# One projection phase, other load and setup orders, written-out ScalarE and VectorE programs and another order of TensorE products in a gated linear-attention kernel

### What is the reference?

```python
xn = _layernorm(x)
x  = x + attn(xn) + ffn(xn)          # ffn: bf16 -> float8_e4m3 -> 512x512 product -> bf16 + bias

# attn
q, k, v = silu(x @ Wq), silu(x @ Wk), silu(x @ Wv)
log_f = log_sigmoid(x @ Wf1 @ Wf2)
gamma = -sigmoid(x @ Wg)
k = l2norm(k); a = k * gamma
def step(S, inp):
    qt, kt, vt, at, gft = inp
    bs1 = einsum('bhk,bhkv->bhv', kt, S)
    S1 = S + at[..., :, None] * bs1[..., None, :]
    S2 = exp(gft)[..., None] * S1
    bs2 = einsum('bhk,bhkv->bhv', kt, S2)
    S3 = S2 + at[..., :, None] * bs2[..., None, :] + kt[..., :, None] * vt[..., None, :]
    o = einsum('bhk,bhkv->bhv', qt, S3)
    return S3, o
out = stack([z, z, o], axis=2).reshape(B, 3 * N, H, HD)[:, -N:]
out = out * sigmoid(x @ Wo1 @ Wo2)
out = layernorm(out) * ln_w @ Wout
```

### What was edited?

- One phase of `project` over all four quarters. TensorE, ScalarE, VectorE and the stores loop over the quarters without q and then over those with it.
- x is loaded first, and every weight has a semaphore of its own, waited for where it is first used. The FP8 preparation of the kernel weights comes after the first block's rows are normalised.
- The state stage's setup comes in two parts: GpSimd makes the identity first and frees the start, then the rest (`late`); VectorE clears five of the tiles.
- ScalarE's and VectorE's programs of the state stage are written out for all 18 items; TensorE's, SyncE's and GpSimd's stay loops.
- On ScalarE the five operations of `exponents` stand behind the steps 0, 1, 2, 5 and 6 of a pass, and the copies of `read_products` behind 13, 14 and 15; before, each set stood together.
- TensorE's tables change: Y products 4, 4, 4, 4 (before 6, 5, 5), products 3, 3, 2 twice (before 2, 2, 2, 2 and 3, 3, 2), and the wide identity product of the maps gets a step to itself, with the rest as 4, 4 (before together with three of 3, 3, 2).
- The gate rows that `finish` needs are loaded during the state stage.

```diff
@@ -124,11 +134,10 @@
                 run(nc, sems, ctx, *args)
             sems.clear(nc)
 
-        for has_q, q0, q1 in ((False, 0, 2), (True, 2, NQ)):
-            phase(project, consts, scratch, x_r, out_r, Wq_d, Wk_d, Wv_d, Wf1_d, Wf2_d, Wg_d, Wo1_d,
-                  kern_d, sin_d, sk_d, bias_d, has_q, q0, q1)
+        phase(project, consts, scratch, x_r, out_r, Wq_d, Wk_d, Wv_d, Wf1_d, Wf2_d, Wg_d, Wo1_d,
+              kern_d, sin_d, sk_d, bias_d)
         weights = {m: top.enter_context(nc.sbuf_tensor(f"w_{m}", shape, F32)) for m, shape in dict(
-            wout=(P, KD, D), wo2=(HD, D), lnw=(P, KD)).items()}
+            wout=(P, KD, D), wo2=(HD, D), lnw=(P, KD), g1=(HD, T)).items()}
         phase(chunks, consts, scratch, weights, Wo2_d, lnw_d, Wout_d)
...
@@ -259,21 +269,23 @@
     dve_steps = sem("dve_steps")
     act_norm, dve_norm = sem("act_norm_steps"), sem("dve_norm_steps")
     kern_steps = sem("kernel_steps")
-    turns = q1 - q0
+    turns = NQ
 
     def in_turns(eng, turn):
 
-        with eng.Fori(0, turns - 1) as i:
-            turn(i, False)
-        turn(turns - 1, True)
+        with eng.Fori(0, Q0) as i:
+            turn(i, False, False)
+        with eng.Fori(Q0, turns - 1) as i:
+            turn(i, True, False)
+        turn(turns - 1, True, True)
...
+            def weights(dst, src, arrived):
+                sp.dma_start(dst, src.rearrange("(k p) n -> p k n", p=P)).then_inc(arrived, 16)
+
             def load_block(i, s):
                 n = i * NB + s
 
                 sp.wait_ge(yo_ready.sem, n * NT + 1)
                 settle(sp, passed_sp)
-                row = (i * NB + (q0 * NB + s)) * BT
+                row = (i * NB + s) * BT
                 sp.dma_start(x[:, s % 2, :, :],
                              x_r[bass.ds(row, BT), :].rearrange("(j p) d -> p j d", p=P)).then_inc(x_in[s % 2], 16)
 
-            def turn(i, last):
+            def turn(i, has_q, last):
                 for s in range(NB):
                     if s + 1 < NB:
                         load_block(i, s + 1)
                     elif not last:
                         load_block(i + 1, 0)
-                    store_block(sp, i, s)
+                    store_block(sp, i, s, has_q)
 
             load_block(0, 0)
+            for c, s in ((0, sin_d), (1, sk_d)):
+                sp.dma_start(scal[:, c:c + 1], s.rearrange("(a n) -> a n", a=1).to_broadcast([P, 1])).then_inc(scales_in, 16)
+            sp.dma_start(scal[:, 2:3], sin_d.rearrange("(a n) -> a n", a=1).to_broadcast([P, 1])).then_inc(scales_in, 16)
+            weights(wsm[:, :, 0:HD], Wf1_d, small_in)
+            weights(wsm[:, :, HD:G0], Wo1_d, small_in)
+            weights(wsm[:, :, G0:G0 + H], Wg_d, small_in)
+            sp.dma_start(wf2[:], Wf2_d).then_inc(small_in, 16)
+            weights(kraw[:], kern_d, kern_in)
+            weights(wk[:], Wk_d, wk_in)
+            weights(wv[:], Wv_d, wv_in)
+            sp.dma_start(bias[:], bias_d.rearrange("(a n) -> a n", a=1).to_broadcast([P, D])).then_inc(bias_in, 16)
+            weights(wq[:], Wq_d, wq_in)
             in_turns(sp, turn)
             sp.wait_ge(stored_y, 16 * turns * NB + 1)
             sp.wait_ge(stored_g, 16 * turns * NB + 1)
-            for sm in (stored_k, stored_a, stored_v, stored_lf) + ((stored_q,) if has_q else ()):
...
@@ -474,23 +500,15 @@
                 dve.wait_ge(kern_steps, ns[0] + 1)
 
             dve.sem_inc(dve_free.sem, 3)
-            dve.wait_ge(loaded, NLOAD * 16 + 1)
             slink(dve.memset(nscale[:], NBIAS))
             slink(dve.memset(g9[:], 0.0))
             slink(dve.memset(keep[:], 1.0))
             slink(dve.memset(keep[:, :, 0:1], 0.0))
+            dve.wait_ge(scales_in, 3 * 16 + 1)
             slink(dve.reciprocal(rsc[:, 0:1], scal[:, 0:1]))
             slink(dve.reciprocal(rsc[:, 1:2], scal[:, 1:2]))
             slink(dve.tensor_tensor(osc[:], scal[:, 0:1], scal[:, 1:2], ALU.mult))
             dve.sem_inc(setup, 1)
-            wtmp = vq[:]
-            slink(dve.tensor_scalar(wtmp, kraw[:], rsc[:, 1:2], None, ALU.mult))
-            slink(dve.tensor_scalar(cq[:].bitcast(U32), wtmp.bitcast(U32), EXP_BITS, None, ALU.bitwise_and))
-            slink(dve.tensor_scalar(cq[:], cq[:], FP8_MIN, FP8_MAGIC, ALU.max, ALU.mult))
-            slink(dve.tensor_tensor(wtmp, wtmp, cq[:], ALU.add))
-            slink(dve.tensor_tensor(kq[:], wtmp, cq[:], ALU.subtract))
-            dve.sem_inc(kern_ready, 1)
-
             def statistics(n, i, s):
 
                 ch = Chain(dve, dve_norm, n, NT + NT + 1 + 4)
...
@@ -580,22 +598,29 @@
                     ch.end()
 
             rows(0, 0, statistics(0, 0, 0))
+            dve.wait_ge(kern_in, 16 + 1)
+            wtmp = vq[:]
+            slink(dve.tensor_scalar(wtmp, kraw[:], rsc[:, 1:2], None, ALU.mult))
+            slink(dve.tensor_scalar(cq[:].bitcast(U32), wtmp.bitcast(U32), EXP_BITS, None, ALU.bitwise_and))
+            slink(dve.tensor_scalar(cq[:], cq[:], FP8_MIN, FP8_MAGIC, ALU.max, ALU.mult))
+            slink(dve.tensor_tensor(wtmp, wtmp, cq[:], ALU.add))
+            slink(dve.tensor_tensor(kq[:], wtmp, cq[:], ALU.subtract))
+            dve.sem_inc(kern_ready, 1)
             in_turns(dve, turn)
...
@@ -616,13 +641,17 @@
                                                     start=(kd == 0), stop=(kd == KD - 1))
                         return last
 
+                    if s == 0:
+                        pe.wait_ge(small_in, 4 * 16 + 1)
                     product(bank_a(), lambda kd: wsm[:, kd, :], G0 + H).then_inc(act_psum.sem, 1)
-                    pe.wait_ge(act_free.sem, act_free.at(n, KD + 1 + 3) + 1)
+                    pe.wait_ge(act_free.sem, act_free.at(n, KD + 1 + 3, has_q) + 1)
                     for g in range(NG):
                         ps = bank_d()
                         nc.tensor.matmul(ps[:], wf2[:, g * P:(g + 1) * P], f1, start=True, stop=True)\
                           .then_inc(dve_psum.sem, 1)
-                    for w in (wk, wv) + ((wq,) if has_q else ()):
+                    for w, arrived in ((wk, wk_in), (wv, wv_in)) + (((wq, wq_in),) if has_q else ()):
+                        if s == 0:
+                            pe.wait_ge(arrived, 16 + 1)
                         for g in range(NG):
                             product(bank_a(), lambda kd: w[:, kd, g * P:(g + 1) * P], P).then_inc(act_psum.sem, 1)
                     pe.wait_ge(k_sq.sem, k_sq.at(n, 1) + 1)
...
+                    assert ja[0] == J and jd[0] == JD
+
+            with pe.Fori(0, Q0) as i:
+                turn(i, False)
+            with pe.Fori(Q0, turns) as i:
+                turn(i, True)
 
...
         body(ITEMS + 1, True, False, False, True, True, None)
+        last()
+
+    def run_written_out(body, last):
+
+        for i in range(ITEMS + 2):
+            make = i < ITEMS
+            body(i, i >= NOQ, make, 1 <= i <= ITEMS, i >= 2, i >= NOQ + 2, i + 1 >= NOQ if i + 1 < ITEMS else None)
         last()
...
@@ -893,7 +936,14 @@
                 ins.then_inc(pool_setup, 1)
                 pool.wait_ge(pool_setup, n[0] + 1)
 
-            for t in (lqx, rr[1], vm, tl, rec, gq, mb, ysb, scur, eye):
+            link(pool.memset(eye[:], 0.0))
+            for h in range(HG):
+                r = slice(h * HD, (h + 1) * HD)
+
+                link(pool.affine_select(out=eye[r, 0:HD], in_=eye[r, 0:HD], compare_op=ALU.not_equal, fill=1.0, base=0,
+                                        pattern=[[-1, HD]], channel_multiplier=1))
+            pool.sem_inc(setup, 1)
+            for t in (tl, mb, ysb, scur):
                 link(pool.memset(t[:], 0.0))
             for t in (lmask, qmask, cmask):
...
@@ -968,26 +1016,35 @@
                 yw = RWQ
 
                 def exponents(i, p):
+
                     j = i * NP + p
                     b = p % 2
                     act.wait_ge(span_ready, j + 1 + 1)
                     act.wait_ge(rows_ready, j + 1)
                     act.activation(en[:, b], dm[:, b], ACT.Exp, scale=-1.0)
+                    yield
                     act.activation(dm[:, b], dm[:, b], ACT.Exp)
+                    yield
                     act.activation(ff[:, b], src[:, p % NB, GO:QO], ACT.Exp)
+                    yield
                     act.activation(he[:, b], he[:, b], ACT.Exp).then_inc(exps, 1)
+                    yield
                     act.activation(vm[:, b, :, 1], src[:, p % NB, VO:GO], ACT.Copy).then_inc(vm_ready, 1)
+                    yield
 
                 def read_products(p):
                     us = slice(p * PU, (p + 1) * PU)
                     b = p % 2
                     act.wait_ge(prods, i * NP + p + 1 + 1)
                     act.activation(dst[:, us, :].rearrange("p (a r) m -> p a r m", r=RB), dslot[:, :, :, 0:MI], ACT.Copy)
+                    yield
                     if has_q:
                         act.wait_ge(aq_free, (i - NOQ) * NP + p + 1)
```

(156 more changed lines are left out.)

41 lines of the change are left out of this document (19 added, 22 removed).

### Where does the old version spend its time?

The page is one execution under the profiler, slowest core; times in us unless marked ns, Lnnn a source line. Parts: engine busy times, 40 slices in busy tenths (PEclk is TensorE's granted clock), DMA queues, the critical chain, the costliest instruction groups (busy, mean ns, idle before and its releaser), DMA issues. The chain is left out here.

```text
span 4192.4 us, 219440 instructions
## 1 busy us (share of the span) xinstructions
PE 3433.3 (82%) x96308; PEld 2390.0 (57%) x96308; DVE 2426.0 (58%) x4281; ACT 1900.9 (45%) x4641; POOL 650.8 (16%) x326
## 2 busy tenths in 40 slices
PE   5999669999543888888888888888888888887868
PEld 2443234444243667666777667667667676766633
DVE  3555334444278766866867867768677686740024
ACT  3655445555222444444444444445454455533334
POOL 2667526465500000000000000000000000000000
PEclk9999789999766999999999999989898899966768
DMA  2333413333253545445545545546554465522233
GB/s 67 117 124 114 135 61 111 112 111 105 83 189 118 186 167 187 174 168 187 184 168 183 178 160 186 170 152 193 160 189 148 149 202 161 177 82 66 82 82 100
DMA packets 338393, 596.40 MB, mean 142 GB/s; under 512 B 95555, under 2 KB 181487, under 8 KB 338085
## 3 DMA queue, kind: packets, MB, share of 16 engines
q1 hardware_dynamic: 333321, 586.63, 42.6%
q10 hardware_dynamic: 4796, 6.71, 0.5%
HBM read 282.51 MB, written 277.17 MB: 134 GB/s over the span
## 5 line engine op out<-in xcount | busy, mean ns | idle before, releaser
L1237 PE MATMUL c_psP<-c_scur,c_mb 64*32 64x64 f32 (+1 forms) x16512 | 795.2, 216 | 252.4 <-ACT c_scur L958 159.4
L958 ACT ACTIVATE c_scur<-c_psP 128x64 f32<-128x64 f32 x2047 | 452.1, 221 | 1212.1 <-PE c_psP L1242 590.9
L1237 PEld LDWEIGHTS c_psP<-c_scur,c_mb 64*32 64x32 f32 x16512 | 534.1, 112 | 400.7 <-issue 286.7
L1262 PE MATMUL c_psD<-c_lqx,c_rr 32*32 32x48 f32 x16384 | 462.6, 219 | 180.1 <-DVEq L1142 167.1
L1262 PEld LDWEIGHTS c_psD<-c_lqx,c_rr 32*32 32x32 f32 x16384 | 347.2, 113 | 248.8 <-issue 197.3
L1295 PEld LDWEIGHTS c_psM<-c_ysb,c_ld 32*64 32x64 f32 x16384 | 371.8, 144 | 140.5 <-issue 72.5
L938 POOL COPY c_save<-c_save 128x64 f32<-128x64 f32 x34 | 13.7, 402 | 2794.6 <-ACTq L965 2791.8
L1262 PE MATMUL c_psC<-c_lqx,c_r 32*32 32x24 f32 x16384 | 421.6, 191 | 23.6 <-issue 23.4
L790 DVE TENSOR_TENSOR c_tmp<-c_tl 128x120 f32<-128x120 f32 (+14 forms) x480 | 408.1, 850 | 56.2 <-DVE c_rec L1161 42.1
L1295 PE MATMUL c_psM<-c_ysb,c_ld 32*64 32x48 f32 x16384 | 424.9, 232 | 0.0
L792 DVE TENSOR_TENSOR c_tl<-c_tl,c_tmp 128x120 f32<-128x120 f32 (+14 forms) x480 | 408.6, 851 | 16.6
(11 more groups left out here) (266 smaller groups left out, 5599.8 us busy)
## 6 DMA issues: line engine op xcount, KB each, us to landing
lv_scr<-c_lv SPq DMA_DIRECT2D x128, 512.0 KB, 5.9
c_ld<-lv_scr SPq DMA_DIRECT2D x128, 512.0 KB, 3.9
gq_scr<-c_gq SPq DMA_DIRECT2D x128, 384.0 KB, 6.7
rec_scr<-c_rec SPq DMA_DIRECT2D x128, 384.0 KB, 4.4
c_rc<-rec_scr SPq DMA_DIRECT2D x128, 384.0 KB, 3.7
c_gq<-gq_scr SPq DMA_DIRECT2D x128, 384.0 KB, 4.6
c_src<-src_scr SPq DMA_DIRECT2D x64, 656.0 KB, 6.1
c_src<-src_scr SPq DMA_DIRECT2D x64, 528.0 KB, 6.0
```

The source lines that it names most:

```text
L958: act.activation(by_side(scur[:, (k + 1) % 2]), states, ACT.Copy).then_inc(s_done, 1)
L1237: last = nc.tensor.matmul(psP[rows, 2 * HD * a + v.start:2 * HD * a + v.stop], mb[side, k, a, 0:HD], scur[side, k % 2, v], start=True, sto ...
L1262: last = nc.tensor.matmul(ps[r, o:o + n], rr[k][r, u], lqx[r, u, x:x + n], start=True, stop=True)
```

### How fast was the old version?

| | before |
|---|---|
| median of 3 runs | 4195.06 us (4194.75 to 4199.13) |
| the profiled execution | 4194.08 us, span 4192.4 us |
| TensorE (PE) busy | 3433.3 us, 82% |
| VectorE (DVE) busy | 2426.0 us, 58% |
| ScalarE (ACT) busy | 1900.9 us, 45% |
| GpSimd (POOL) busy | 650.8 us, 16% |
| mean granted TensorE clock | 0.877 of full speed |

### What was predicted before the run?

The prediction took three seams and TensorE's wait for ScalarE's state copy to set the gain: 22 + 65 + 22 + 70 + 10 + 3 = 192 us, so about 4003 us; with give-back 4012 us, range 3955 to 4085.

### Did it help?

Change in run time: -4.9%.

The changed kernel takes 3992.71 us (median of 4 runs, 3987.25 to 3995.11). The ratio to the kernel before is 0.951, 95% interval [0.9493, 0.9526]: 204 us faster, from 4197.1 us (the median with a fourth run of the kernel before) to 3992.7 us. The forecast was 4012 us, in 3955 to 4085.

What follows compares the result with a forecast made beforehand.

Steps and rivals of the forecast that it cites:

- The allowance: Whole kernel: some give-back because other waits lie just behind the removed ones, moving the forecast from about 4003 to 4012 us.
- Start: Kernel start: x loaded first and weights prepared after the first rows take about 22 us off the path.
- Between the projections: Seam between the two projections, TensorE idle or empty in 475:550: one phase has no such seam, about 65 us.
- Nothing else changes there: Projection blocks: they keep their content, so beyond the removed seam no other time changes.
- Into the state stage: Setup in 1125:1150, only GpSimd working: only the identity before the start, VectorE filling five tiles, about 22 us.
- in parallel with the first load: State stage setup: VectorE fills five tiles while the first load runs, part of the about 22 us.
- State stage: State stage: 70 us from spreading ScalarE's activations plus an estimated 10 us from the even order of products.
- the bursts: State stage: TensorE waits 92.6 us for state copies behind five activations; spreading them one to a step saves 70 us.
- The order of products: State stage: the even order fills TensorE's small gaps, an estimated 10 us.
- The rival, long programs that run short of instructions: ScalarE's and VectorE's written-out programs: roughly 2,000 state copies each 0.15 us later, about 4300 us; chance of slower 0.05.
- Finish: Finish at the kernel's end: moved gate rows save 3 us.

### Why was the prediction right?

The forecast added six savings up to 192 us and took 9 us off for other waits that would move up: 183 us. The measured gain is 204 us. The allowance led away from the measured time, and four terms were mis-sized, in both directions: against their terms the three seams gave 14 us less, the state stage and the finish 26 us more. That the sum came this close is in part luck.

**The main cause.** The gain is time in which TensorE stood still, at three seams (20.6 + 57.0 + 17.2 = 94.8 us between fixed points of the two traces) and in the state stage (95.4 us). The largest single part of the state stage is ScalarE's burst of five exponent operations. It stood between two copies of the serial state; with the burst alone put back the kernel took 4071.7 us, 79 us more than the changed kernel.

**Start, forecast 22, measured 20.6 us.** Right. TensorE starts at 25.8 us instead of 46.3, because x is loaded first and the FP8 weights are prepared behind the first rows. The forecast had the statistics at about 15 us; they begin at 16.5, behind the three tiny loads of the scales. The loads that VectorE waited for before were eleven, not twelve.

**Between the projections, forecast 65, measured 57 us.** The seam itself was priced right: from one block's first transpose to the next the seam took 121.5 us and takes 55.3 now, 66.2 us less. "Nothing else changes there" was wrong: the other 14 block periods together take 9.3 us more. One grew from 54.7 to 57.8 us, at the turn of the loop over the quarters, where TensorE waits 3.9 us for ScalarE; with two phases put back it takes 54.9. The first block with q takes 71.0 us instead of 67.4. Two later ones take 70.6 us instead of 68.9, with a wait of over 3 us for ScalarE's copies of k; with two phases put back two blocks still take 70.6, so that part does not come from the merging of the phases. With two phases put back the kernel took 4034.9 us, only 42 us more, since the new load order alone already shortens the second start by 22.5 us.

**Into the state stage, forecast 22, measured 17.2 us.** Two steps failed. VectorE was to clear five tiles "in parallel with the first load". In the code the load waits for a credit that VectorE gives only after the five clears, and in the trace it is issued right behind the last of them, 6.3 us after the phase's first operation. And VectorE and GpSimd now work at once. The changed kernel's timeline there:

```profile
1056.33 1.34 DVE L1135 MEMSET c_gq<- 128x1536 f32 x1 [0.27 <-issue]
...
1057.83 16.60 SPq L845 DMA_DIRECT2D c_src<-src_scr  x4
...
1060.08 4.55 POOL L950 TENSOR_SCALAR_AFFINE_SELECT c_tl<-c_tl 128x4096 f32<-128x4096 f32 x1
...
1062.05 2.88 DVE L1161 TENSOR_TENSOR c_dm<-c_src 128x288 f32<-128x288 f32 x1 [4.38 <-DMA c_src<-src_scr]
...
1065.79 0.46 DVE L1161 TENSOR_TENSOR c_dm<-c_src 128x288 f32<-128x288 f32 x1 [0.22 <-DVE c_he L1162]
```

The first subtraction takes 2.88 us; the same one a little later takes 0.46. It ends 0.3 us behind GpSimd's mask operation of 1060.08 to 1064.63, 2.4 us later than it would at 0.46 us. The Trainium skill, page GPSIMD Engine Reference, section Key points, says that GpSimd shares its SBUF interfaces with VectorE and collides with its instructions that have two SBUF inputs. By that rule the trace agrees: this one has two. That it waited for the mask operation is inferred from these times; no run moved it.

**State stage, forecast 80, measured 95.4 us.** The forecast took 70 us for the bursts from one row, the 92.6 us that TensorE waited for the state copy before. The size holds (69 us with both bursts back, 79 us with the exponents' alone), but the row was not all the bursts'. Five of its 130 waits, 2.6 to 3.4 us each and 14.8 us together, fall at the turns of ScalarE's loop; at the one looked at, ScalarE is idle for 5.1 us just before, with nothing shown to wait for, and no burst stands there. With the bursts put back and no loops, none is over 0.9 us. The order of products was put at 10 us and is 23 us by the run with the old tables. The written-out programs were put at nothing, as a risk only, and are worth 28 us: with loops on ScalarE and VectorE the kernel took 4020.4 us. At the turns looked at ScalarE stands for 4.5 and 6.05 us with nothing that the profile shows to wait for, TensorE waits 2.8 to 5.3 us for it, and the granted clock drops to its lower level, which costs 2.3 us more at the first. The three overlap: put back together they cost 88 us, not 120.

**The rival, long programs that run short of instructions, 4300 us.** It went the other way. The changed kernel's longer programs move 0.96 MB through one of its two instruction queues, the kernel with loops 1.45 MB; the other queue moves 1.57 MB in both.

```profile
q14 instruction: 117, 0.96, 0.1%
```

The Trainium skill, page Runtime: NRT & Kernel Launch, section Instruction fetch mechanics, says that instructions stream in sequentially and that a taken jump to a place outside the small window has to fetch it first. By that rule the trace agrees: the two turns of the loop that were looked at show such a stall, 4.5 and 6.05 us, and the same turns in straight code show none. The trace does not show what ScalarE does in that time, so that it is a fetch stays inferred.

**The allowance for other waits that move up, 9 us, was not needed in the sum.** A little of this is there: the last two item periods took 9.6 us more, with the mean clock down to 0.66 and 0.58 from 0.70 and 0.68. With the tables or the loops put back the very last period has 0.68 and 0.69 again and is 8 and 13 us shorter. But with only the projection put back in two phases, and the same state stage, it has 0.63 and is 6 us shorter too, so that a part of this may be the difference of two executions. What pulls the clock down stays open.

**Finish, forecast 3, measured 13.5 us.** The term counted the load, not what queued behind it. Before, ScalarE computed the second gate ahead of the root of the first row's variance. That gate needed gate rows that came in only 14 us after the phase's first load, and the variance, ready at 4036.95 us, waited 8.3 us behind it. The edit does two things here, of which its list names one: the gate rows are loaded during the state stage, and ScalarE's second gate now comes behind that root (`gates(1)` has moved into the loop). By the traces TensorE's first output product comes 35.2 us after the last state swap before and 23.2 us after it now. No run put either part back, so their shares stay open.

### What carries over to other kernels?

Where a small serial step goes back and forth between two engines, put at most one unrelated operation between two of its steps, and only one that fits into the other engine's time. The waiter's row for that step gives a first price, but look at its longest wait: where that is far above the mean, the row holds a second cause. An engine on such a chain should not jump back at a moment when the other waits for it: writing its program out is worth trying early. Price a seam from one block's start to the next across it, look for what an early start still waits for, and run the parts both alone and together, because what they save or cost at the same place overlaps.

### What did the runs show of the hardware?

- With its state-stage program in a loop ScalarE was idle for 6.05 and 4.5 us at the two turns looked at, and for 26.4 us ahead of state copies in all (23.4 us in the kernel before, 0 written out). TensorE showed gaps of 5.8 to 6.6 us at four turns of the second half.
- After under 1 us of work in 6.8 us, TensorE's next five matmul groups of the chain took 0.64 us instead of 0.41, at a granted clock of 0.50, and the five steps took 6.85 us instead of 4.55: a wait of 4.4 us cost 2.3 us more.
- A VectorE subtraction of 128x288 with two SBUF inputs took 2.88 us instead of 0.46 beside a GpSimd mask operation of 4.55 us, and ended 0.3 us behind it.
